# Graph network on one core: gate bias as two fp32r rows, and a new order of the first stage

## The edit

The gate bias is loaded to 33 partitions instead of 128. ScalarE makes an fp32r copy of it (BG), GpSimd replaces its row 32 with the remainder, and a matrix of fp32r ones in rows 0 and 32 (ROWS2) adds both rows in one pass: 8 matmuls in place of 12 of plain f32. TensorE then computes the first half of the query product, then the packed counts, the counts of relation 2, a half (128 query rows) of the second part of the query product, the degrees, the other half, and the last degrees. VectorE makes the one-hots of relation 2 before it unpacks the counts. ScalarE's high parts of the root weights are made when the first half of the query product is done. The buffers of BG and ROWS2 overlay space that is used later.

```diff
@@ -104,6 +104,9 @@
         S1 = nc.alloc_sbuf_tensor_at("S1", [P, EC, NODES], BF16, offset=at_h)
         SMALL = 16 * 7
         WH = [nc.alloc_sbuf_tensor_at(f"WH{i}", [P, KC, 2, P], F32R, offset=at_h + 1024 * (12 + 6 * i)) for i in range(3)]
+        BG = nc.alloc_sbuf_tensor_at("BG", [33, FEAT], F32R, offset=at_h + 1024 * 20)
+        ROWS2F = nc.alloc_sbuf_tensor_at("ROWS2F", [33, P], F32, offset=at_h + 1024 * 23)
+        ROWS2 = nc.alloc_sbuf_tensor_at("ROWS2", [33, P], F32R, offset=at_h + 1024 * 23 + 512)
         AI = sb("AI", [P, NT, NODES])
 
         base = (nc.sbuf_base + 63) // 64 * 64
@@ -232,6 +235,7 @@
         qd_in = [sem("qd_in0"), sem("qd_in1")]
         w_used = sem("w_used")
         pool_step, consts = sem("pool_step"), sem("consts")
+        rows2_set, bg_hi, bg_ready, half_read = sem("rows2_set"), sem("bg_hi"), sem("bg_ready"), sem("half_read")
         dve_step = sem("dve_step")
         sel_ready, s1_ready, e_ready = sem("sel_ready"), sem("s1_ready"), sem("e_ready")
         chunk_ready = sem("chunk_ready")
@@ -364,7 +368,11 @@
             then(nc.gpsimd.iota(iota1[:], pattern=[[1, NODES]], base=1, channel_multiplier=0,
                                 allow_small_or_imprecise_dtypes=True))
             nc.gpsimd.tensor_copy(iotab[:], iota1[:]).then_inc(consts, 1)
-            pool.dma_start(biasN[:, 5, :], A["bg"].partition_broadcast(P)).then_inc(bg_in, 16)
+            pool.dma_start(biasN[0:33, 5, :], A["bg"].partition_broadcast(33)).then_inc(bg_in, 16)
+            then(nc.gpsimd.memset(ROWS2F[:], 0.0))
+            then(nc.gpsimd.memset(ROWS2F[0:1, :], 1.0))
+            nc.gpsimd.memset(ROWS2F[32:33, :], 1.0).then_inc(rows2_set, 1)
+            pool.wait_ge(rows2_set, 1)
             then(nc.gpsimd.iota(relid[:], pattern=[[1, R34]], base=0, channel_multiplier=0,
                                 allow_small_or_imprecise_dtypes=True))
             then(nc.gpsimd.iota(pidx1[:], pattern=[[0, 1]], base=1, channel_multiplier=1,
@@ -382,6 +390,10 @@
             then(nc.gpsimd.memset(ident[:], 0.0))
             nc.gpsimd.affine_select(out=ident[:], in_=ident[:], compare_op=ALU.not_equal, fill=1.0, base=0,
                                     pattern=[[-1, P]], channel_multiplier=1).then_inc(consts, 1)
+            pool.wait_ge(consts, 2)
+            pool.wait_ge(bg_hi, 2)
+            nc.gpsimd.tensor_tensor(BG[32:33, :], biasN[32:33, 5, :], BG[32:33, :].bitcast(F32), ALU.subtract).then_inc(bg_ready, 1)
+            pool.wait_ge(bg_ready, 1)
             pool.wait_ge(w_in[0], 16)
             pool.dma_start(xN[:], A["x"].rearrange("(t p) f -> p t f", p=P)).then_inc(x_in, 16)
             pool.dma_start(xT[:], turned(A["xT"])).then_inc(x_in, 16)
@@ -552,11 +564,16 @@
                 return mm
 
 
-            pe.wait_ge(consts, 2)
-            pe.wait_ge(bg_in, 16)
-            for at in range(4 * 3):
-                pe.matmul(PS[:, at // 2, (at % 2) * THIRD:(at % 2 + 1) * THIRD], ones[0:1, :],
-                          biasN[0:1, 5, at % 3 * THIRD:(at % 3 + 1) * THIRD], start=at % 2 == 0, stop=False, skip_group_check=True)
+            pe.wait_ge(bg_ready, 1)
+            for u in range(2):
+                for bank, at, f, n in ((0, 0, 0, 512), (1, 0, 512, 256), (1, 256, 0, 256), (2, 0, 256, 512)):
+                    pe.matmul(PS[:, 3 * u + bank, at:at + n], ROWS2[:], BG[:, f:f + n], start=at == 0, stop=False,
+                              skip_group_check=True)
+            pe.wait_ge(q_in[0], 16)
+            for q in range(3):
+                pe.wait_ge(w_in[0] if q == 2 else first_in[q], 16)
+                mm = natural3(qT[0], W[0], last=True, thirds=[q])
+            mm.then_inc(q_done, 1)
             for c in range(EC):
                 h, i = divmod(c, EHALF)
                 pe.wait_ge(chunk_ready, c + 1)
@@ -565,21 +582,22 @@
                                    start=i == 0 and s == 0, stop=i == EHALF - 1 and s == NT - 1, skip_group_check=True)
                 if i == EHALF - 1:
                     mm.then_inc(cnt_summed, 1)
-            pe.wait_ge(q_in[0], 16)
-            for q in range(3):
-                pe.wait_ge(w_in[0] if q == 2 else first_in[q], 16)
-                mm = natural3(qT[0], W[0], last=True, thirds=[q])
-            mm.then_inc(q_done, 1)
-
+            pe.wait_ge(e_ready, R3)
+            pe.wait_ge(half_read, 1)
+            for s in range(NT):
+                for c in range(EC):
+                    mm = pe.matmul(PS[:, 6, s * NODES:(s + 1) * NODES], S1[:, c, s * P:(s + 1) * P], E[0][:, c, :],
+                                   start=c == 0, stop=c == EC - 1)
+            mm.then_inc(cnt_summed, 1)
+            pe.wait_ge(q_in[1], 16)
+            natural3(qT[1], W[0], bank=3, last=True, tiles=[0])
+            pe.wait_ge(consts, 2)
             pe.wait_ge(cnt_copied, 2)
             for s in range(NT):
                 mm = pe.matmul(PS[:, 7, :], ones[:], CNT[:, 0:2, s, :], start=s == 0, stop=s == NT - 1)
             mm.then_inc(deg_spread, 2)
-            counts(2, 0, bank=6)
-            pe.wait_ge(q_in[1], 16)
-            natural3(qT[1], W[0], bank=3, last=True, tiles=[0])
+            natural3(qT[1], W[0], bank=3, last=True, tiles=[1]).then_inc(w_used, 1)
             spread_counts(2, CNT[:, 2], bank=7)
-            natural3(qT[1], W[0], bank=3, last=True, tiles=[1]).then_inc(w_used, 1)
             pe.wait_ge(qg_ready, 4)
 
             def first_product(p):
@@ -1071,17 +1089,21 @@
                     act.wait_ge(wr_used, w - 2)
                 nc.scalar.copy(WH[(w + 1) % 3][:], third_turned(W[m % 2], w % 3)).then_inc(wr_hi, 1)
 
-            act.wait_ge(cnt_summed, 1)
-            third_hi_first(0)
-            third_hi_first(1)
+            act.wait_ge(rows2_set, 1)
+            nc.scalar.copy(ROWS2[:], ROWS2F[:]).then_inc(bg_hi, 1)
+            act.wait_ge(bg_in, 16)
+            nc.scalar.copy(BG[:], biasN[0:33, 5, :]).then_inc(bg_hi, 1)
             for t in range(NT):
                 act.wait_ge(q_done if t == 0 else w_used, 1)
                 if t == 0:
+                    third_hi_first(0)
+                    third_hi_first(1)
                     act.wait_ge(x_in, 32)
                     nc.scalar.copy(TS[0][:], xT[:]).then_inc(xs1_hi, 1)
                 for j, h in product(range(2), range(2)):
                     nc.scalar.copy(query_rows(0, t, j, h), query_sums(t, j, h)).then_inc(qg_hi, 1)
                 if t == 0:
+                    act.wait_ge(cnt_copied, 2)
                     counts_copy(2, CNT[:, 2], bank=6)
                     act.wait_ge(cnt_summed, R3)
                     third_hi_first(2)
@@ -1386,6 +1408,8 @@
                                 ).then_inc(chunk_ready, 1)
 
             dve.wait_ge(chunk_ready, EC)
+            then(V.scalar_tensor_tensor(out=ekey[:, 0, :], in0=keyf[:, 2, :], scalar=2.0, in1=keyf[:, 1, :], op0=ALU.is_equal, op1=ALU.mult))
+            onehot(E[0], ekey[:, 0, :]).then_inc(e_ready, R3)
             for h in range(2):
                 dve.wait_ge(cnt_summed, h + 1)
                 both = PS[:, 6 + h, :].rearrange("p (s n) -> p s n", s=NT)
@@ -1393,10 +1417,9 @@
                 then(V.tensor_scalar(NRM[:, 0], both, STEP / 4, 1.0 / STEP, ALU.subtract, ALU.mult))
                 then(V.tensor_scalar(high, NRM[:, 0], ROUND, ROUND, ALU.add, ALU.subtract))
                 then(V.scalar_tensor_tensor(out=low, in0=high, scalar=-STEP, in1=both, op0=ALU.mult, op1=ALU.add))
+                dve.sem_inc(half_read, 1)
             V.tensor_tensor(CNT[:, 0], CNT[:, 0], NRM[:, 1], ALU.add).then_inc(cnt_copied, 1)
             V.tensor_tensor(CNT[:, 1], CNT[:, 1], NRM[:, 2], ALU.add).then_inc(cnt_copied, 1)
-            then(V.scalar_tensor_tensor(out=ekey[:, 0, :], in0=keyf[:, 2, :], scalar=2.0, in1=keyf[:, 1, :], op0=ALU.is_equal, op1=ALU.mult))
-            onehot(E[0], ekey[:, 0, :]).then_inc(e_ready, R3)
             onehot(E[1], keyf[:, 1, :]).then_inc(d1_ready, 1)
 
             def normalise_counts(n):
```

## The program it belongs to

```python
def _gate(h, q, Wg, bg, Wq, bq):              # q: 8 x 64 query rows of 768
    hg = jnp.einsum('bnf,gf->bng', h3, Wg[:, :F])
    qg = jnp.einsum('blf,gf->blg', q, Wg[:, F:]) + bg      # query product and gate bias
    attn = jax.nn.sigmoid(hg[:, :, None, :] + qg[:, None, :, :])
    ...
def _rgcn(x, W_rel, W_root, bias, src, dst, etype):        # three relations
    xr = jnp.einsum('ni,rio->rno', x, W_rel)
    out = x @ W_root + bias
    for r in range(3):
        m = etype == r
        s = jax.ops.segment_sum(jnp.where(m[:, None], xr[etype, src], 0.0), dst, num_segments=n)
        c = jax.ops.segment_sum(m.astype(x.dtype), dst, num_segments=n)
        out = out + s / jnp.maximum(c, 1.0)[:, None]
    ...
```

## The kernel as it stood

| what | before |
|---|---|
| median of the runs | 1166.58 us |
| the profiled execution's own time | 1168.65 us |
| its span in the trace | 1166.9 us |
| TensorE busy, share of the span | 1103.3 us, 95% |
| VectorE busy | 761.0 us, 65% |
| ScalarE busy | 572.4 us, 49% |
| GpSimd busy | 180.0 us, 15% |
| GpSimd's last constant ends | 6.99 us |
| gate bias lands after its transfer's issue at 1.65 us | 5.0 us |
| GpSimd L392, low part of weights, 128 x 1536, of the first 87 us | 3471 ns each |
| TensorE L576, degrees of relations 0 and 1, 4 records | 1.88 us |
| last third of the query weights has landed | 17.2 us |
| root weights have landed | 29.2 us |

### One profiled run, no edit

One profiled execution on the slowest core, in us unless ns is written; L12 is line 12 of the kernel. 1 busy time (PEld: TensorE's weight loads), 2 busy tenths in 40 slices (PEclk: granted clock), 3 DMA queues, 4 the chain that ended last, 5 costly groups with the idle time before them and its releaser, 6 DMA issues.

```text
span 1166.9 us, 17791 instructions
## 1 busy us (share of the span) xinstructions
PE 1103.3 (95%) x7530; PEld 917.5 (79%) x7530; DVE 761.0 (65%) x1066; ACT 572.4 (49%) x603; POOL 180.0 (15%) x96
## 2 busy tenths in 40 slices
PE   7999998999999999998999789999999999999987
PEld 6889985444799954447599779867999999999984
DVE  7994755888534258885353644245888888888862
ACT  0433226888333268882242533124666666666630
POOL 2434613555000035550000000000000000000000
PEclk9999999999899999999998899799999999999998
DMA  8042285221142552112242004405877777777730
GB/s 286 11 151 95 83 279 140 74 56 38 56 177 92 198 154 73 56 37 81 81 147 99 1 1 163 158 1 178 269 245 243 245 244 246 244 245 243 247 113 28
DMA packets 82211, 162.71 MB, mean 139 GB/s; under 512 B 4050, under 2 KB 60142, under 8 KB 81838
## 3 DMA queue, kind: packets, MB, share of 16 engines
q1 hardware_dynamic: 80736, 151.86, 38.9%
q0 software_dynamic: 1392, 9.66, 3.2%
HBM read 157.86 MB, written 0.80 MB: 136 GB/s over the span
## 4 chain that ended last, share of the span: by engine, by line
PE 68%; DVE 19%; ACT 6%; issue 4%; DMA 1%; POOL 1%; SPq 0%; DVEq 0%; ACTq 0%; POOLq 0%
PE PS L963 12%; PE PS L830 7%; PE PS L712 6%; PE PS L464 6%; PE PS L626 4%; PE PS L728 4%; PE PS L451 4%; DVE Wlo L1743 3%; PE PS L602 3%; PE PS L977 3%; PE PS L946 3%; ACT Whi L1288 3%; PE PS L882 3%; PE PS L533 2%; DVE PRD L1534 2%
## 5 line engine op out<-in xcount | busy, mean ns | idle before, releaser
L1743 DVE TENSOR_TENSOR Wlo<-W,Whi 128x2304 fp32r<-128x2304 f32 x68 | 173.7, 2556 | 43.5 <-ACT Whi L1288 43.4
L1288 ACT CAST Whi<-W 128x2304 fp32r<-128x2304 f32 x68 | 144.4, 2126 | 0.1
L963 PE MATMUL PS<-Whi,Mhi 128*128 128x384 f32 x408 | 139.6, 342 | 3.4 <-DVE Mlo L1772 3.4
L963 PE MATMUL PS<-Wlo,Mhi 128*128 128x384 f32 x408 | 136.5, 335 | 0.0
L963 PE MATMUL PS<-Whi,Mlo 128*128 128x384 f32 x408 | 136.5, 335 | 0.0
L425 POOL TENSOR_TENSOR PRDP<-arena 128x1024 f32<-128x1024 f32 x48 | 114.5, 2385 | 119.9 <-PE PS L728 88.4
L712 PE MATMUL PS<-QH,SEL 128*128 128x512 f32 x384 | 116.9, 426 | 9.7 <-DVE arena L1534 3.6
L712 PEld LDWEIGHTS PS<-QH,SEL 128*128 128x128 f32 x384 | 65.5, 190 | 60.7 <-DVE PRD L1534 22.7
L1155 ACT ACTIVATE arena<-PS 128x1024 f32<-128x1024 f32 x96 | 98.4, 1025 | 27.8 <-PE PS L712 27.8
L1155 ACT ACTIVATE PS<-PS 128x1024 f32<-128x1024 f32 x96 | 98.0, 1021 | 0.0
L963 PEld LDWEIGHTS PS<-Whi,Mhi 128*128 128x128 f32 x408 | 76.7, 188 | 8.2 <-DVE Mlo L1772 8.2
(11 more groups left out here) (269 smaller groups left out, 2428.8 us busy)
## 6 DMA issues: line engine op xcount, KB each, us to landing
W<-in_L_rel SPq DMA_DIRECT2D x68, 1152.0 KB, 5.6
W<-in_W_rel SPq DMA_DIRECT2D x6, 2304.0 KB, 8.4
W<-in_W SPq DMA_DIRECT2D x6, 2304.0 KB, 8.4
arena<-in_qU SPq DMA_DIRECT2D x96, 128.0 KB, 2.6
W<-in_WqT SPq DMA_DIRECT2D x4, 2304.0 KB, 9.2
W<-in_W_root SPq DMA_DIRECT2D x2, 2304.0 KB, 13.3
W<-in_WgT SPq DMA_DIRECT2D x2, 2304.0 KB, 8.9
QH<-QH POOLq DMA_DIRECT2D x2, 1536.0 KB, 10.3
```

The costliest lines, as they stand in the source:

```text
L963: mm = pe.matmul(PS[:, 4 + s % 2, 0:HALF], MS[a][mb][:, k, j * P:(j + 1) * P], WS[b][w % 3][:, k, :], start=n == 0, stop=n == 17)
L1288: nc.scalar.copy(WS[0][w % 3][:], W[(FIRST34 + r) % 2][:, :, q * HALF:(q + 1) * HALF]).then_inc(w_hi, 1)
L1743: V.tensor_tensor(WS[1][w % 3][:], W[(FIRST34 + r) % 2][:, :, q * HALF:(q + 1) * HALF], WS[0][w % 3][:].bitcast(F32), ALU.subtract).then_i ...
```

## On the chip

Run time went up by 0.76%.

| what | before | after |
|---|---|---|
| median of the runs | 1171.52 us of 7 (six from 1166.46 to 1175.41, one of 2735.20) | 1179.22 us of 7 (1173.90 to 1182.17) |
| ratio to the kernel before | | 1.0076, 95% interval 1.0043 to 1.0110 |
| the profiled execution's own time | 1168.65 us | 1173.90 us |
| its span | 1166.9 us | 1172.2 us |

A forecast was written before the change was run, and what follows sets the result against it. The prediction took TensorE and VectorE both to bound this stage, VectorE last by a little. It summed 1166.6 + 2 (later degree sums) + 1 (collision) = about 1169.5 us, 8 times in 10 between 1165.5 and 1174.

The forecast's parts named there:

- The saving on TensorE: First stage's gate bias: one fp32r pass estimated at 2.5 us instead of 10.60; TensorE's 8 us turn into idle time.
- VectorE gets the degree sums later: VectorE's normalising before the first product: starts at 52.9 to about 54 us instead of 50.01, losing 3 to 4 us.
- The collision of GpSimd's subtractions with VectorE's last normalising: After the next weights' earlier load: GpSimd's subtractions may fall on VectorE's last normalising and adds; up to 4 us, 1 counted.

## Review

### Why the prediction missed

The change puts the gate bias into one fp32r pass and moves the first half of the query product and all edge counts ahead of the degree sums. I forecast 1169.5 us, 3 us more than before, with a change within 0.5% the likeliest; it came out 0.76% slower (interval 0.43% to 1.10%), about 8.9 us, with a median of 1179.22 us. The direction and the mechanism were right; one term of the sum was much too small, and another was missing.

- **The saving on TensorE is real and worth nothing there: right.** I expected TensorE to be done early and to wait for VectorE. The bias fell from 10.60 to 2.93 us (I had 2.5), and TensorE stood idle for 6.26 us before its first product, waiting for VectorE's low part of xT. I called this idle time 8 us, but my own figures (free at 63 us, product at 68.5) gave 5.5.
- **VectorE gets the degree sums later: right.** I summed 52.9 to 54 us and a loss of 3 to 4; it resumed at 54.20 us instead of 50.01, 4.2 us later. It won back 1.7 us on a normalising multiply that had stood under a GpSimd subtraction, and ended xT's low part at 68.9 us (forecast 68.5).
- **The collision of GpSimd's subtractions with VectorE's last normalising: this step failed in its size.** GpSimd subtracts the high part of the next weights from them, and I wrote that this may fall on VectorE's last normalising multiply and the adds behind it, "up to 4 us more, of which I count 1". It was 6.47 us: the multiply took 3.99 us instead of 0.69, the add 3.86 instead of 0.69. I had seen that a multiply of 0.69 us took 2.37 us beside a subtraction, but not followed the two timelines to see that two subtractions of 3.5 us each meet two short operations, and that each of these waits to the subtraction's end. In the kernel before, the adds were over at 77.28 us, 1.6 us ahead of the subtractions, which waited for the next weights. With the weights' buffer free at 61.97 us instead of 67.84, the subtractions waited for the product only and came 1.7 us earlier, while VectorE came 2.5 us later.
- **The clock: left out.** The sum had no term for it. Behind the 6.5 us that the collision made TensorE wait, eight matmul records of the first aggregate took 3.54 us instead of 1.99, at a granted clock that was 0.71 on average over 11 us: 1.55 us more. The clock was 1.00 throughout this stage before.

The main cause of the slowdown is this collision: 6.47 us, and 1.55 us of lower clock behind it, of the 10.5 us by which this stage, up to VectorE's first operation behind the first relation, ended later in the trace. With GpSimd's subtractions held back until VectorE's adds were done, and nothing else altered, the multiply took 0.69 us again and the kernel took 0.9993 of the time of before (interval 0.9962 to 1.0024): no loss was left that the times can show, although TensorE's first idle time, the halved clock behind it and the late degree sums were all still there. In the trace, the stage ended 8.0 us earlier, and 2.5 us later than in the kernel before; these 2.5 us are what the late degree sums, the idle time and the halved clock cost by themselves. With the degree sums early but the collision left in, the ratio stayed at 1.0053 (1.0023 to 1.0084). With both repaired it was 0.9989 (0.9962 to 1.0015).

The range ended at 1174 us. With 6.5 in place of 1 for the collision and 1.5 for the clock, the same sum is 1166.6 + 2.5 + 6.5 + 1.5 = 1177 us. The measured ratio, on the same 1166.6 us, gives 1175.5 us.

What stays open: how much of the changed kernel's time beyond this stage is due to where its stretches at the lower clock fall. The profiled executions differ between the first and the last sigmoid of the gate (183 to 527 us) by some 5.7 us, with stretches at the lower clock in the kernel before and none in the changed one; no run isolated it.

### What to carry to other kernels

Work taken off an engine that another one paces is worth what the other can use: with the new bias alone VectorE came only 1.8 us earlier for 7.7 us less bias work on TensorE. When a reorder frees a buffer earlier, ask what its load releases and lay that beside the critical engine's timeline: here each GpSimd operation of 3.5 us cost the short VectorE operation that met it 3.2 or 3.3 us. A wait that held the GpSimd operations back until VectorE had passed gave that back, and the clock behind it too, 8.0 us in all in the trace.

### What the hardware showed

- A GpSimd subtraction in SBUF stops some of VectorE's operations that read and write SBUF: f32 multiplies and adds of two SBUF inputs (0.69 to 3.99 and 3.86 us) and bf16 one-hots (34 in 10.37 us instead of 6.75). It does not stop all of them: an f32 reciprocal of 128 x 256 took 1.75 us beside it and without. Nor does it stop one with an operand in PSUM: the query split took 7.11 us both beside 6.93 us of subtractions and without.
- The old bias, 12 matmuls with one row of weights, took 10.60 us, 0.88 us for each 256 columns of f32, while the query product's 256 columns took 0.44 us (36 records, two for each product, in 7.93 us). It kept this half pace for all of its 10.60 us, although the record has the granted clock at 1.00 there. Why is not shown. The new bias, 3,072 columns of fp32r on 33 rows, took 2.93 us, 0.95 ns a column.
